# Six of eight column regions re-loaded, on two queues, with three block buffers and rings of three

**Profiler page.** How to read it: one execution, slowest core, us unless ns; L and a number is a source line. 1 busy time by engine, 2 the same in 40 slices (tenths; PEclk the granted TensorE clock), 3 DMA queues, 4 the chain that set the end, 5 groups by cost and what they waited for, 6 DMA issues and landing times.

```text
span 1702.3 us, 27861 instructions
## 1 busy us (share of the span) xinstructions
PE 1647.5 (97%) x7936; PEld 1404.7 (83%) x7936; DVE 1332.6 (78%) x2362; ACT 1290.2 (76%) x4152; POOL 1317.8 (77%) x1094
## 2 busy tenths in 40 slices
PE   4889999999999999999999999999999999999997
PEld 3667888888888888888888888888888888888876
DVE  6998777787777877777787878777787777877775
ACT  4777877777777777777777778777777777777663
POOL 3667888888788787888878788787878878787774
PEclk9999999999999999999999999999999999999998
DMA  9999999999899989999898999989899998999983
GB/s 286 302 299 288 317 275 280 280 289 297 252 310 266 292 261 297 294 272 289 264 305 266 289 291 265 289 272 290 282 276 302 269 285 271 290 288 270 291 253 106
DMA packets 361691, 474.94 MB, mean 279 GB/s; under 512 B 29249, under 2 KB 218945, under 8 KB 361537
## 3 DMA queue, kind: packets, MB, share of 16 engines
q1 hardware_dynamic: 343680, 456.76, 89.4%
q10 hardware_dynamic: 17856, 16.39, 3.2%
HBM read 456.52 MB, written 16.52 MB: 278 GB/s over the span
## 4 chain that ended last, share of the span: by engine, by line
PE 90%; DVE 4%; issue 2%; ACTq 1%; ACT 1%; SPq 1%; POOL 1%; DMA 0%; DVEq 0%
PE out L531 13%; PE out L533 13%; PE out L532 13%; PE col_t L446 9%; PE out2b L509 7%; PE out2b L515 7%; PE out2b L512 7%; PE out2a L509 7%; PE out2a L515 6%; PE out2a L512 6%; DVE acc L740 2%; ACTq L580 1%; PE proj L460 1%; DVE col_t L858 1%; PE proj L475 1%
## 5 line engine op out<-in xcount | busy, mean ns | idle before, releaser
L413 POOL TENSOR_TENSOR row_lo<-quad_nat,row_hi 128x512 fp32r<-128x512 f32 x640 | 817.4, 1302 | 233.3 <-ACT row_hi L634 232.9
L874 DVE TENSOR_TENSOR col_lo<-col_t,col_hi 128x512 fp32r<-128x512 f32 x1024 | 698.8, 682 | 349.9 <-ACT col_hi L644 347.9
L644 ACT ACTIVATE col_hi<-col_t 128x512 fp32r<-128x512 f32 x1024 | 608.1, 594 | 345.2 <-PE col_t L446 316.8
L413 POOL TENSOR_TENSOR row_lo<-plain_nat,row_hi 128x512 fp32r<-128x512 f32 x384 | 492.2, 1303 | 136.3 <-ACT row_hi L634 136.3
L531 PE MATMUL out<-col_hi,h_hi 128*128 128x512 f32 x1024 | 437.9, 428 | 27.6 <-DVE col_lo L874 23.5
L858 DVE STREAM_TRANSPOSE col_t<-squares 128x512 f32<-128x512 f32 x640 | 456.1, 713 | 5.9 <-DMA squares<-in_adj 5.9
L446 PE MATMUL col_t<-ident,plain_nat 128*128 128x128 f32 x1536 | 418.1, 273 | 9.6 <-DMA plain_nat<-in_adj 9.6
L634 ACT ACTIVATE row_hi<-quad_nat 128x512 fp32r<-128x512 f32 x640 | 400.9, 626 | 24.7 <-PE out2a L515 10.2
L533 PE MATMUL out<-col_hi,h_lo 128*128 128x512 f32 x1024 | 406.3, 397 | 0.0
L532 PE MATMUL out<-col_lo,h_hi 128*128 128x512 f32 x1024 | 400.3, 391 | 0.0
L446 PEld LDWEIGHTS col_t<-ident,plain_nat 128*128 128x128 f32 x1536 | 305.5, 199 | 24.1 <-issue 9.5
(11 more groups left out here) (68 smaller groups left out, 1292.9 us busy)
## 6 DMA issues: line engine op xcount, KB each, us to landing
squares<-in_adj SPq DMA_DIRECT2D x1280, 128.0 KB, 4.3
quad_nat<-in_adj SPq DMA_DIRECT2D x160, 1024.0 KB, 6.9
plain_nat<-in_adj SPq DMA_DIRECT2D x96, 1024.0 KB, 8.4
rows<-in_x ACTq DMA_DIRECT2D x16, 256.0 KB, 3.5
hp_hi<-h_hi_rows SPq DMA_DIRECT2D x15, 256.0 KB, 3.5
hp_lo<-h_lo_rows SPq DMA_DIRECT2D x15, 256.0 KB, 4.4
y_rows<-rows ACTq DMA_DIRECT2D x15, 256.0 KB, 4.2
acc<-in_x SPq DMA_DIRECT2D x40, 64.0 KB, 4.9
```

Source lines behind the costliest of these rows:

```text
L413: nc.gpsimd.tensor_tensor(row_lo[:, k % RING, :], row_tile(k), row_hi[:, k % RING, :].bitcast(F32), ALU.subtract).then_inc(row_lo_done, 1)
L644: nc.scalar.activation(col_hi[:, slot, :], col_t[k % RING][:, :], ACT.Copy, accum_out=colsum[:, t, half:half + 1]).then_inc(col_hi_done, 1)
L874: nc.vector.tensor_tensor(col_lo[:, slot, :], col_t[k % RING][:, :], col_hi[:, slot, :].bitcast(F32), ALU.subtract).then_inc(col_lo_done, 1)
```

**Timings so far.**

- median of 3 runs (lowest, highest): 1710.88 us (1706.99, 1713.1)
- the profiled execution: its time, its span: 1704.13 us, 1702.3 us
- TensorE busy, granted clock: 1647.5 us (97%), 0.994
- VectorE / ScalarE / GpSimd busy: 1332.6 / 1290.2 / 1317.8 us
- DMA moved, mean: 474.94 MB, 279 GB/s
- DMA share, queue of SyncE / of ScalarE: 89.4% / 3.2%

**Task.**

```python
def _message(X, A, W):
    deg = jnp.sum(A, axis=1, keepdims=True)
    A_norm = A / jnp.where(deg > 0, deg, 1.0)
    return A_norm @ X @ W

h = jnp.maximum(_layernorm(x, axis=-1), 0.0)
x = x + _message(h, adj, W_in) + _message(h, adj.T, W_out)
```

**Change tried.** One region (4) moves from the plain to the quad kind. A region's squares are loaded in four transfers of 256 KB in place of sixteen of 128 KB, two of them issued by SyncE and two by ScalarE, after the first tile of the region before. Blocks of the quad kind get a third buffer. All rings have three slots, counted through the panels, and the freed PSUM bank serves the last projection.

```diff
-    RING = 4
+    QUAD_BUFS = 3
+    RING = 3
-    PLAIN_REGIONS, QUAD_REGIONS = (0, 4, 7), (1, 2, 3, 5, 6)
-    REGION_AFTER = {0: 0, 2: 1, 5: 2, 8: 3, 11: 4}
+    PLAIN_REGIONS, QUAD_REGIONS = (0, 7), (1, 2, 3, 4, 5, 6)
+    REGION_AFTER = {0: 0, 2: 1, 5: 2, 8: 3, 10: 4, 13: 5}
...
-        quad_nat = sb("quad_nat", [P, BUFS, Q, BW])
+        quad_nat = sb("quad_nat", [P, QUAD_BUFS, Q, BW])
...
+        spare = pb("spare")
...
             def load_block(p, b):
-                    before = ROW_SLOT["quad", (i - BUFS) % QUADS] + (0 if i >= BUFS else -BLOCKS)
+                    before = ROW_SLOT["quad", (i - QUAD_BUFS) % QUADS] + (0 if i >= QUAD_BUFS else -BLOCKS)
...
             def load_region(p, j):
-                for q in range(Q):
-                    for a in (0, 2, 1, 3):
-                        quad = first_col + SPAN * a
-                        sp.dma_start(squares[S * a:S * a + S, turn % BUFS, Q * q:Q * q + Q],
-                                     adj_squares[p][:, q, :, quad:quad + SPAN]).then_inc(squares_loaded[turn % BUFS], 16)
+                for a in (0, 1):
+                    quad = first_col + SPAN * a
+                    sp.dma_start(squares[S * a:S * a + S, turn % BUFS].rearrange("p (q b) w -> p q b w", b=Q),
+                                 adj_squares[p][:, :, :, quad:quad + SPAN]).then_inc(squares_loaded[turn % BUFS], 16)
...
         def _(act):
+            def load_upper_region(p, j):
+                turn = REGIONS * p + j
+                wait(act, col_t_done, REGION_TILES * (turn - 1))
+                first_col = REGION * QUAD_REGIONS[j]
+                for a in (2, 3):
+                    quad = first_col + SPAN * a
+                    act.dma_start(squares[S * a:S * a + S, turn % BUFS].rearrange("p (q b) w -> p q b w", b=Q),
+                                  adj_squares[p][:, :, :, quad:quad + SPAN]).then_inc(squares_loaded[turn % BUFS], 16)
...
             def split_units(p, half, last=False):
-                    b, q, slot = k // Q, k % Q, k % RING
+                    b, q, slot = k // Q, k % Q, unit % RING
...
+                    if k in QUAD_UNITS and QUAD_UNITS.index(k) % REGION_TILES == 0:
+                        following = QUAD_UNITS.index(k) // REGION_TILES + 1
+                        if following < REGIONS:
+                            load_upper_region(p, following)
+                        elif not last:
+                            load_upper_region(p + 1, 0)
...
-                        wait(dve, col_hi_done, unit - 2)
-                        wait(dve, col_lo_done, unit - 2)
+                        wait(dve, col_hi_done, unit + 2 - RING)
+                        wait(dve, col_lo_done, unit + 2 - RING)
                         transpose_quad(p, k + 1)
```

More of the change, by code:

```diff
@@ L100, in gnn_layer_kernel @@
     FINISH_ORDER = EARLY + TAIL + [KEPT]
-    assert D == P and PANELS == BLOCKS and UNITS % RING == 0 and PLAINS % BUFS == 0 and QUADS % BUFS == 0
+    assert D == P and PANELS == BLOCKS and PLAINS % BUFS == 0 and QUADS % QUAD_BUFS == 0
     assert CHUNKS[0] == ("plain", 0) and PLAIN_REGIONS[0] == 0 and PLAIN_REGIONS[-1] == N // REGION - 1
-    assert len(TAIL) <= RING - 1
+    assert len(TAIL) <= RING
     adj_panels = adj.rearrange("(n p q) j -> n p q j", p=P, q=Q)
@@ L198, in gnn_layer_kernel @@
         plain_loaded = [sem("plain_loaded0"), sem("plain_loaded1")]
-        quad_loaded = [sem("quad_loaded0"), sem("quad_loaded1")]
+        quad_loaded = [sem(f"quad_loaded{n}") for n in range(QUAD_BUFS)]
         squares_loaded = [sem("squares_loaded0"), sem("squares_loaded1")]
@@ L249, in block_buffer @@
         def block_buffer(chunk):
-            return (plain_nat if plain(chunk) else quad_nat)[:, chunk[1] % BUFS]
+            return plain_nat[:, chunk[1] % BUFS] if plain(chunk) else quad_nat[:, chunk[1] % QUAD_BUFS]
         def block_loaded(eng, p, chunk):
-            per_panel = (PLAINS if plain(chunk) else QUADS) // BUFS
-            loaded = (plain_loaded if plain(chunk) else quad_loaded)[chunk[1] % BUFS]
-            eng.wait_ge(loaded, 16 * (per_panel * p + chunk[1] // BUFS + 1))
+            kind, i = chunk
+            if plain(chunk):
+                eng.wait_ge(plain_loaded[i % BUFS], 16 * (PLAINS // BUFS * p + i // BUFS + 1))
+            else:
+                eng.wait_ge(quad_loaded[i % QUAD_BUFS], 16 * (QUADS // QUAD_BUFS * p + i // QUAD_BUFS + 1))
         def row_tile(k):
@@ L355, in load_block @@
                 else:
-                    before = ROW_SLOT["quad", (i - BUFS) % QUADS] + (0 if i >= BUFS else -BLOCKS)
+                    before = ROW_SLOT["quad", (i - QUAD_BUFS) % QUADS] + (0 if i >= QUAD_BUFS else -BLOCKS)
                     wait(sp, row_lo_done, UNITS * p + Q * before + Q)
-                    loaded = quad_loaded[i % BUFS]
+                    loaded = quad_loaded[i % QUAD_BUFS]
                 first_col = BW * block_of(chunk)
@@ L412, in split_units @@
                     pool.wait_ge(row_hi_done, UNITS * p + k + 1)
-                    nc.gpsimd.tensor_tensor(row_lo[:, k % RING, :], row_tile(k), row_hi[:, k % RING, :].bitcast(F32),
+                    nc.gpsimd.tensor_tensor(row_lo[:, (UNITS * p + k) % RING, :], row_tile(k), row_hi[:, (UNITS * p + k) % RING, :].bitcast(F32),
                                             ALU.subtract).then_inc(row_lo_done, 1)
@@ L441, in _, with transpose @@
         def _(pe):
-            def transpose(k, t):
+            def transpose(p, k, t):
                 (_, i), tile = col_chunk(k)
                 source = plain_nat[:, i % BUFS, t, :].rearrange("p (k c) -> p c k", c=Q)
-                return nc.tensor.transpose(col_t[k % RING][:, P * t:P * t + P], source[:, tile, :], ident[:, :])
+                return nc.tensor.transpose(col_t[(UNITS * p + k) % RING][:, P * t:P * t + P], source[:, tile, :], ident[:, :])
             def wait_transpose(p, k):
@@ L492, in multiply_units @@
                         wait_transpose(*((p, ahead) if ahead < UNITS else (p + 1, ahead - UNITS)))
-                        transpose(ahead % UNITS, 0)
+                        transpose(p + ahead // UNITS, ahead % UNITS, 0)
                     pe.wait_ge(row_lo_done, unit + 1)
@@ L510, in multiply_units @@
                     if transposes:
-                        transpose(ahead % UNITS, 1)
+                        transpose(p + ahead // UNITS, ahead % UNITS, 1)
                     nc.tensor.matmul(o2, hi, row_lo[:, slot, :], start=False, stop=False)
                     if transposes:
-                        transpose(ahead % UNITS, 2)
+                        transpose(p + ahead // UNITS, ahead % UNITS, 2)
                     nc.tensor.matmul(o2, lo, row_hi[:, slot, :], start=False,
@@ L517, in multiply_units @@
                     if transposes:
-                        transpose(ahead % UNITS, 3).then_inc(transposed, 1)
+                        transpose(p + ahead // UNITS, ahead % UNITS, 3).then_inc(transposed, 1)
                     pe.wait_ge(col_lo_done, unit + 1)
@@ L539, in _ @@
             for t in range(Q - 1):
-                transpose(0, t)
-            transpose(0, Q - 1).then_inc(transposed, 1)
+                transpose(0, 0, t)
+            transpose(0, 0, Q - 1).then_inc(transposed, 1)
             multiply_units(0)
@@ L547, in _ @@
                 project_chunk(chunk, col_t[n])
-            project_panel(LAST, col_t[RING - 1])
+            project_panel(LAST, spare)
             project_chunk(KEPT)
@@ L643, in split_units @@
                     t = Q * CHUNKS.index(chunk) + tile
-                    nc.scalar.activation(col_hi[:, slot, :], col_t[k % RING][:, :], ACT.Copy,
+                    nc.scalar.activation(col_hi[:, slot, :], col_t[slot][:, :], ACT.Copy,
                                          accum_out=colsum[:, t, half:half + 1]).then_inc(col_hi_done, 1)
+                    if k in QUAD_UNITS and QUAD_UNITS.index(k) % REGION_TILES == 0:
[4 more added lines that the diff above has]
+                            load_upper_region(p + 1, 0)
                     if first:
@@ L675, in _ @@
             act.dma_start(w_out_sb[:, :], w_out).then_inc(w_loaded, 16)
+            load_upper_region(0, 0)
             deviation(0)
@@ L856, in transpose_quad @@
                 if t == 0:
-                    dve.wait_ge(squares_loaded[slot], 16 * Q * Q * (turn // BUFS + 1))
-                nc.vector.transpose(col_t[k % RING][:, :].rearrange("p (i s) -> p i s", s=S),
+                    dve.wait_ge(squares_loaded[slot], 16 * Q * (turn // BUFS + 1))
+                nc.vector.transpose(col_t[(UNITS * p + k) % RING][:, :].rearrange("p (i s) -> p i s", s=S),
                                     squares[:, slot, :, S * t:S * t + S]).then_inc(col_t_done, 1)
@@ L873, in split_units @@
                     dve.wait_ge(col_hi_done, unit + 1)
-                    nc.vector.tensor_tensor(col_lo[:, slot, :], col_t[k % RING][:, :], col_hi[:, slot, :].bitcast(F32),
```

(3 more changed lines are left out.)

**Effect.** The kernel now needs 20.1% more time.

The kernel takes 2051.62 us after the change (median of 4 runs, 2047.98 to 2065.56) against 1711.18 us before: ratio 1.2009, 95% interval 1.1946 to 1.2072. It is 340 us slower. The profiled execution took 2048.26 us, its span is 2046.5 us. Medians are over all runs and ratios leave disturbed runs out; where the two part, a time "by its ratio" is given beside the median.

What follows compares the result with a forecast made beforehand. DMA transfers were taken as the bound: 474.9 MB at 311 GB/s plus 33.6 MB at 258 GB/s, 1527 + 130 = 1657 us, and some 13 us at both ends, giving 1670 us (1638 to 1718 in 8 of 10 cases).

Steps and rivals of the forecast that it cites:

- TensorE's gain (61 us): In the steady part, 128 plain units turned into quad units each cost TensorE 0.48 us less, 61 us in all.
- Rings of three cost little: ScalarE, VectorE and GpSimd each have slack over 1.37 us a unit except in short bursts, so shorter rings cost little.
- The added bytes at 258 GB/s, the rest at 311 GB/s, 1657 us in all: Transfers over the whole kernel: 474.9 MB take 1527 us, the re-load's 33.6 MB 130 us, above TensorE's 1650 us floor.
- squares move 258 GB/s: Rate of a stretch of squares at a share of 1.13, used to price the added region's 33.6 MB at 130 us.
- The strongest way to slower: Transfers still waiting for buffers hold only the 292 GB/s of 100 to 200 us; 508.5 MB then take 1741 us.
- lets the queue stay full: Claim that the third block buffer keeps the transfer queue full; no separate size given.

**Why the prediction was wrong.**

The prediction of 1670 us said that TensorE would be freed of 61 us, that the transfers would become the bound at 1657 us and take a third of that back, and that rings of three would cost little. The kernel took 2052 us. **Main cause: the transfers became the bound, as forecast, but far more slowly than forecast, first because the re-load was put into an order that writes long stretches into half of the partitions, second because loading a sixth region already costs more time than TensorE is freed of.** By experiment, from the 1709 us of the kernel before: with the sixth region alone 1845 us (+136), with rings of three and the third buffer too 1856 us (a step that is not clear of the spread), with the new load on top 2052 us (+195). The parts make each other worse: the new load alone, with five regions, took 1768 us, only 60 us more than before.

- **TensorE's gain (61 us): right in kind, and near in size.** With the sixth region's work for the engines but without its transfer the kernel took 1662 us, 47 us under before. Four transposes cost TensorE 0.49 us a unit there, 0.48 in the forecast. Of the missing 14 us the trace shows where: TensorE's waits for VectorE and GpSimd rose from 35 to 52 us. Whether the shorter rings are the reason was not tried.
- **Rings of three cost little: held, as far as was tried.** Together with the third buffer they added some 10 us where the transfers were the bound, within the spread, and the kernel that leaves out the sixth transfer ran with them at 1662 us. ScalarE's issues of squares took 0.65 us each (median), 0.55 in the forecast.
- **"The added bytes at 258 GB/s, the rest at 311 GB/s, 1657 us in all": the step that failed first.** 311 GB/s was the rate of 80 us in the first panel, taken as one that all panels can hold. With six regions loaded in the old way the steady part moved 279 GB/s at a share of 0.97: 508.5 MB in a span of 1840 us. A share of 0.93 before the change had meant nearly full, as the prediction itself said; what it then did was to scale the time by the best rate seen. Why the rate stays at 279 to 273 GB/s isn't settled. With a third buffer SyncE's wait for a free block fell from 642 to 111 us and the time did not fall, but SyncE's issues of squares grew from 842 to 1262 us, and the DMA share fell to 0.72 for 4 us while it was issuing. So a bound by the issues of many small transfers on one queue is not ruled out beside one by bytes.
- **The form of the load was given no term: the step that failed most.** The prediction counted bytes and issue times, and read "squares move 258 GB/s" as a property of squares. It belongs to their order: before, 128 KB went to quarters 0, 2, 1, 3 in turn, a quarter being 32 partitions. The new load writes 1 MB to partitions 0 to 63 on one queue and 1 MB to 64 to 127 on the other, and a stretch of SyncE's squares almost alone moved 203 GB/s at a share of 1.13. With one queue and the same 128 KB transfers, issued quarter after quarter in place of in turn, the time rose from 1.085 to 1.215 times that of the kernel before, by 12%, and stretches of squares alone fell from 257 to 209 GB/s. Having two queues is not the cause: all four large transfers on one queue took 2082 us. That the half of the partitions is the reason is argued, not shown. The Trainium skill, "SBUF — State Buffer", section "Door 1: The DMA port swizzle (why `[64,N]` ≈ `[32,N]`)", has partitions 0 to 63 behind eight of the sixteen DMA ports, no more than 0 to 31 reach, with 196 GB/s measured for them at 1 MiB. The traces here are near that rate, 203 to 209 GB/s, where one half is written at a time, and in the kernel after both queues together, on both halves, moved 347 GB/s from 224 to 227 us; but from 382 to 383.5 us they moved 218 GB/s in the same way, which the halves don't explain. Whether it is the half or the quarter of partitions that counts, or the order in which the matrix is read, which changes along with it, was not tried.
- **The strongest way to slower that was named, transfers that wait for buffers and hold only 292 GB/s (1741 us), had the direction but not the reason.** The steady part moved 251 GB/s, which is some 2025 us for the 508.3 MB, at a share of 1.06, so the DMA engines were not idle while SyncE waited for buffers.
- **The third buffer "lets the queue stay full": not shown.** In the kernel after, SyncE waited 832 us for free blocks, more than the 460 us before. With the old load the third buffer, tried together with the rings of three, cut this wait from 642 to 111 us, and the kernel was no faster (1845 and 1856 us).

In the same traces TensorE itself got slower. Its 7424 matmuls took 1590 us of busy time at a mean granted clock of 0.993 where the sixth transfer was left out, and 1718 us at 0.930 after the change: 128 us more for the same instructions. After 4 us from 899 us in which it was busy for 0.27 us, and 2 us in which it did nothing, it got 0.50 from 905 to 907 us, the lower of its two levels (1.2 and 2.4 GHz), and 1.00, the upper, from 908 us on. How much of the 128 us lies on the path that sets the end was not tried.

**What to carry to other kernels.**

A DMA share of 0.93 is no reserve: before trading engine time for bytes, price the bytes at the steady rate, not at the best stretch, and treat the outcome as transfer-bound. Here 508.5 MB at the 282 GB/s of the steady part before give 1803 us, and the sixth region alone, loaded in the old way, took 1845 us. When merging small loads into large ones, look at which partitions each stretch of the queue writes: the order of transfers can be worth more than fewer, larger ones. And test such a change in parts, since here a gain of 47 us and two losses of 136 and 195 us lay in one diff, and the second loss was only 60 us without the first.

**What the runs showed of the hardware that was not expected.**

- The order of transfers on a single queue changed the rate of squares from 209 to 257 GB/s at a share of 1.14 and 1.13, packets and bytes alike. So a share above 1 doesn't say how many bytes flow.
- The two new queues together can be fast or slow with the same transfers: 347 GB/s from 224 to 227 us, 218 GB/s from 382 to 383.5 us, both with squares alone and in equal parts. What makes the difference was not tried.
- A small store behind large loads on the same queue can wait long: `y_rows` (256 KB) took a median of 4.2 us to land before and 17.1 us after, when ScalarE's queue also held 1 MB of squares a region; ScalarE waited 66 us for it in 13 panels, and its landing is 11% of the chain. With all squares on SyncE's queue it was 7.6 us, and the wait was gone, but the kernel was no faster (2082 us). The split of queues alone doesn't do it: with the same two queues and five regions it landed in 5.8 us.
